# A routing chain moved into the last attention batch of a two-layer block, and the steps around it re-ordered

**Trace summary.** One profiled execution on the slowest core, in us unless ns is written; L12 is line 12 of the kernel. 1 busy time (PEld: TensorE's weight loads), 2 busy tenths in 40 slices (PEclk: granted clock), 3 DMA queues, 4 the chain that ended last, 5 costly groups with the idle time before them and its releaser, 6 DMA issues.

```text
span 1082.6 us, 14392 instructions
## 1 busy us (share of the span) xinstructions
PE 1026.4 (95%) x5218; PEld 831.1 (77%) x5218; DVE 506.4 (47%) x1391; ACT 479.9 (44%) x877; POOL 305.6 (28%) x432
## 2 busy tenths in 40 slices
PE   7989998897999999999999999999999999999996
PEld 4757776665778987886789878867898788788885
DVE  6567766746633362555333624553336245133311
ACT  1345442643544453445444544454445345443431
POOL 0025553311161154222611442225114422012111
PEclk9989998998999999999999999999999999999999
DMA  9930001641266365342663744436637544344540
GB/s 333 375 104 2 2 3 57 220 153 40 83 213 225 137 214 156 117 136 88 224 228 117 228 147 125 125 94 234 210 129 222 156 121 152 117 128 145 152 139 22
DMA packets 44276, 158.93 MB, mean 147 GB/s; under 512 B 6448, under 2 KB 6832, under 8 KB 43306
## 3 DMA queue, kind: packets, MB, share of 16 engines
q0 software_dynamic: 29952, 104.88, 31.1%
q1 hardware_dynamic: 10826, 40.63, 10.9%
q10 hardware_dynamic: 3424, 12.45, 2.9%
HBM read 138.01 MB, written 29.36 MB: 155 GB/s over the span
## 4 chain that ended last, share of the span: by engine, by line
PE 75%; DVE 7%; POOL 6%; ACT 4%; issue 4%; DMA 3%; DVEq 0%; POOLq 0%; ACTq 0%
PE psum L987 48%; POOL slots L2227 4%; PE psum L870 2%; DMA slot_rows<-slots 2%; PE psum L893 2%; PE psum L1064 2%; PE psum L1066 2%; PE psum L1065 2%; PE psum L1040 1%; PE psum L692 1%; PE psum L668 1%; PE psum L706 1%; PE psum L880 1%; PE psum L722 1%; PE psum L605 1%
## 5 line engine op out<-in xcount | busy, mean ns | idle before, releaser
L2214 POOL DMA_DIRECT2D mlp_pieces<-in_mlp x176 | 96.9, 557 | 446.6 <-PE psum L987 440.2
L987 PE MATMUL psum<-hidden_a_high,mlp_pieces 128*128 128x512 f32 x512 | 208.0, 406 | 5.3 <-DVE hidden_a_low L2059 5.3
L987 PE MATMUL psum<-hidden_b_high,mlp_pieces 128*128 128x512 f32 x512 | 202.9, 396 | 0.0
L987 PE MATMUL psum<-hidden_a_low,mlp_pieces 128*128 128x512 f32 x512 | 201.5, 394 | 0.0
L987 PE MATMUL psum<-hidden_b_low,mlp_pieces 128*128 128x512 f32 x512 | 199.7, 390 | 0.0
L2059 DVE TENSOR_TENSOR hidden_a_low<-hidden_a,hidden_a_high 128x512 fp32r<-128x512 f32 x128 | 88.2, 689 | 177.3 <-ACT hidden_a_high L1455 176.7
L2059 DVE TENSOR_TENSOR hidden_b_low<-hidden_b,hidden_b_high 128x512 fp32r<-128x512 f32 x64 | 44.3, 693 | 175.0 <-ACT hidden_b_high L1455 148.2
L987 PEld LDWEIGHTS psum<-hidden_a_high,mlp_pieces 128*128 128x128 f32 x512 | 97.3, 190 | 29.8 <-DVE hidden_a_low L2059 7.6
L987 PEld LDWEIGHTS psum<-hidden_a_low,mlp_pieces 128*128 128x128 f32 x512 | 97.4, 190 | 22.0 <-issue 2.6
L1472 ACT ACTIVATE hidden_a<-psum,mlp_scales 128x512 f32<-128x512 f32 x64 | 44.2, 690 | 156.4 <-PE psum L987 156.3
L987 PEld LDWEIGHTS psum<-hidden_b_high,mlp_pieces 128*128 128x128 f32 x512 | 96.2, 188 | 20.1 <-issue 0.8
(11 more groups left out here) (290 smaller groups left out, 1832.0 us busy)
## 6 DMA issues: line engine op xcount, KB each, us to landing
mlp_pieces<-in_mlp POOLq DMA_DIRECT2D x176, 512.0 KB
slots<-in_zeros SPq DMA_DIRECT2D x3, 3072.0 KB, 37.5
yrows<-expert_rows ACTq DMA_DIRECT2D x18, 512.0 KB, 2.7
mlp_piece_to_examine<-in_mlp SPq DMA_DIRECT2D x16, 512.0 KB, 4.4
slot_rows<-slots SPq DMA_DIRECT2D x15, 512.0 KB, 4.9
x_residual<-in_x SPq DMA_DIRECT2D x4, 1024.0 KB, 24.3
out<-x_residual SPq DMA_DIRECT2D x8, 512.0 KB
expert_in<-in_Wi SPq DMA_DIRECT2D x1, 2048.0 KB, 16.0
```

The costliest lines, as they stand in the source:

```text
L987: last = mm(o, a, b, start=(k == 0 and i == 0), stop=(k == n_k - 1 and i == len(parts) - 1))
L2214: pool.dma_start(mlp_ring[:, r % RING, :], d["mlp"][r % NCHECK]).then_inc(ring_in[r % RING], 16)
```

**Old kernel.**

| what | value |
|---|---|
| median of 3 runs | 1083.78 us (1083.14 to 1087.67) |
| the profiled execution: its time, its span | 1084.55 us, 1082.6 us |
| TensorE busy | 1026.4 us, 95% |
| VectorE, ScalarE, GpSimd busy | 506.4, 479.9, 305.6 us |
| 140 to 170 us: TensorE busy, granted clock | 25.07 of 30 us, 0.89 |
| 170 to 200 us | 27.61 of 30 us, 0.99 |
| 200 to 220 us | 16.46 of 20 us, 0.95 |
| 220 to 240 us | 18.57 of 20 us, 0.92 and 1.00 |
| 240 to 260 us | 13.39 of 20 us, 0.94 and 0.54 |
| 330 to 360 us (inside the MLP) | 30.00 of 30 us, 1.00 |

**Task.**

```python
x = x + tanh(g_xattn[0]) * xattn0(layernorm(x), ctx)   # both directions, gated sum; ctx has 77 rows
x = x + tanh(g_ffn[0])   * moe(layernorm(x))           # below
x = x + tanh(g_xattn[1]) * xattn1(layernorm(x), ctx)   # one projection W, relu, softmax over 77
x = x + tanh(g_ffn[1])   * mlp(layernorm(x))           # below

def moe(x):                       # 8 experts, top 2
    probs = softmax(x @ Wr)
    topk_p, topk_i = top_k(probs, 2)
    # each of the two chosen: (x @ Wi[e]) @ Wo[e], summed with topk_p as weights

def mlp(x):                       # ternary weights with a scale per output column
    h = silu(lin(x, w1)) * lin(x, w2)        # 256 -> 1024
    h = gelu(lin(h, h1)); h = gelu(lin(h, h2))   # 1024 -> 1024, exact gelu
    return lin(h, w3)                        # 1024 -> 256
```

**Patch.** The norm, transposes, high and low parts of the first dense group, and its router product, are placed between the sums of the last attention batch, in other PSUM banks; its logits are transposed behind the first expert product. The looks at the weight slices on ScalarE are spread anew: 16 up to the softmax of the last pass and 6 after it, with one before each of the first sums. In the last pass the second attention's steps come one or two expert products sooner; VectorE sums up the looks and normalises the MLP's first group before its last additions, and TensorE transposes that group before the weight flag's product. Memory fills move into earlier places. In the MLP, ranking and slot tiles come one chunk later, with two or three pairs of slot tiles in a chunk. GpSimd inverts the deviations of group 0 ahead of those of the last batch's second half.

```diff
 
+        def turn_bank(g, j):
+
+            return 4 + j % 2 if g == 0 else j % 2
+
+        def first_turn(g, j):
+
+            return g == 0 and j < 2
+
+        def route_bank(g):
+
+            return 6 if g == 0 else 0
...
         def pairs_at(c):
 
-            return (2 * (c - 2), 2 * (c - 2) + 1) if c >= 2 else ()
+            return {3: (0, 1), 4: (2, 3, 4), 5: (5, 6), 6: (7, 8, 9), 7: (10, 11)}.get(c, ())
...
+
+            def b_turn(g, s, tiles):
+                for j in tiles:
+                    pe.wait_ge(xn_r, NT + 1 + j + G * g)
+                    if first_turn(g, j):
+                        pe.wait_ge(e1_r, NT)
+                    else:
+                        pe.wait_ge(xT_r, NT - 1 + j + G * g)
+                    transposes(xn[:, s * G + j, :], turn_bank(g, j), tp)
+
+            def b_route_T(g, s):
+                pe.wait_ge(xT_r, NT + G + G * g)
+                if g == 0:
+                    pe.wait_ge(t2_v, B)
+                n = 0
+                for k in range(KC):
+                    for a, c in ((xTh, wrh), (xTl, wrh), (xTh, wrl)):
+                        last = mm(ps[0:E, route_bank(g), :], c[:, k, :], a[:, s, k, :],
+                                  start=(n == 0), stop=(n == 3 * KC - 1))
+                        n += 1
+                last.then_inc(rt_ps, 1)
...
                 a_sum(c - 1, 5)
                 if c < B - 1:
                     a_turn(c + 1, range(0, 4))
+                else:
+                    b_turn(0, 0, (0, 1))
                 a_sum(c - 1, 6)
                 if c < B - 1:
                     a_turn(c + 1, range(4, JT))
+                else:
+                    b_turn(0, 0, (2, 3))
                 a_sum(c - 1, 7)
+                if c == B - 1:
+                    pe.wait_ge(xT_r, NT + G)
                 a_probs_T(c)
+            b_route_T(0, 0)
             pe.wait_ge(ua_r, NT - JT)
             pe.wait_ge(ub_r, NT - JT)
...
 
-
...
                 for i in range(G * E // 2):
+                    if before is None and i < 2:
+                        pe.wait_ge(p1t_v, 2 * B - 1 + i)
+                        pe.wait_ge(p1l_v, 2 * B - 1 + i)
                     b_experts(g, s, i)
+                    if before is None and i == 0:
+                        b_route(0, None)
+                    if before is None and i == 2:
+                        pe.wait_ge(lg_r, 1)
                     if before is None and i % 2 == 0:
                         a_sum(B - 1, i // 2)
...
                         b_route(g + 1, g)
 
+            def d_turn(n):
+                for pair in range(2):
+                    pe.wait_ge(xn_r, XT0 + 2 * pair + 2 + G * n)
+                    transpose_pair(xd, pair, tp)
+
             def b_last_pass(g, s):
 
                 for i in range(G * E // 2):
                     b_experts(g, s, i)
-                    if i == 4:
+                    if i == 3:
                         pe.wait_ge(lg_r, ND)
                         c_turn(0)
+                    if i == 4:
+                        c_project(0)
                     if i == 6:
-                        c_project(0)
+                        c_scores_T(0, 0)
                     if i == 7:
-                        c_scores_T(0, 0)
-                    if i == 8:
                         c_scores(0)
-                    if i == 10:
+                    if i == 9:
                         c_probs_T(0)
-                    if i == 12:
+                    if i == 11:
                         c_attend(0, 0)
+                d_turn(0)
                 check_weights()
 
-            b_turn(0, 0, range(G))
-            b_route_T(0, 0)
-            b_route(0, None)
             b_pass(0, 0, None)
             pe.wait_ge(ua_r, NT)
             pe.wait_ge(ub_r, NT)
...
                                 if layer and c == HC - 1 and k == 1:
                                     last.then_inc(xd_free, 1)
                             last.then_inc(d2_ps, 1)
-                            if s is not None and layer == 0 and c == 0:
+                            if s is not None and layer == 0 and c == 1:
                                 r_rank(s)
                             if s is not None and layer == 1:
-                                if c == 1:
+                                if c == 2:
                                     columns = s_columns(s, 0)
                                     s_turn(s * PAIRS)
                                     s_turn(s * PAIRS + 1)
...
                 a_sum(c - 1, 5)
                 if c < B - 1:
                     a_turn(c + 1, range(0, 4))
+                else:
+                    b_high(0, 0, (0, 1))
                 a_normalise_probs(c, 1)
                 a_sum(c - 1, 6)
                 if c < B - 1:
                     a_turn(c + 1, range(4, JT))
+                else:
+                    b_high(0, 0, (2, 3))
                 a_sum(c - 1, 7)
                 a_probs_T(c)
+            b_logits(0)
+            b_exp(0)
 
...
 
-            def b_pass(g, s):
-
-                b_high(g, s, range(G))
-                b_logits(g)
-                b_exp(g)
-
-            b_pass(0, 0)
+            examine(range(0, 1))
             a_sum(B - 1, 0)
             b_high(1, 1, (0, 1))
+            examine(range(1, 2))
             a_sum(B - 1, 1)
             b_high(1, 1, (2, 3))
+            examine(range(2, 3))
             a_sum(B - 1, 2)
             b_logits(1)
-            examine(range(0, 2))
+            examine(range(3, 5))
             a_sum(B - 1, 3)
-            examine(range(2, 4))
+            examine(range(5, 7))
             a_sum(B - 1, 4)
-            examine(range(4, 6))
+            examine(range(7, 9))
             a_sum(B - 1, 5)
             b_exp(1)
-            examine(range(6, 7))
+            examine(range(9, 10))
             a_sum(B - 1, 6)
-            examine(range(7, 9))
+            examine(range(10, 12))
             a_sum(B - 1, 7)
-            examine(range(9, 13))
+            examine(range(12, 14))
             c_turn(0)
-            examine(range(13, 14))
             c_project(0)
+            examine(range(14, 15))
             c_scores_T(0, 0)
-            examine(range(14, 15))
+            examine(range(15, 16))
             c_exp(0)
-            examine(range(15, 16))
             c_probs_T(0)
             examine(range(16, NCHECK))
             act.wait_ge(fl_ps, 1)
-            act.activation(flag[:], ps[0:1, 1, 0:1], ACT.Copy).then_inc(fl_r, 1)
+            act.activation(flag[:], ps[0:1, 3, 0:1], ACT.Copy).then_inc(fl_r, 1)
 
 
...
             for e in range(5, E):
                 expert(e)
             kept_context()
+            dve.memset(lg[:, 0:2, :], FAR).then_inc(y_free, 1)
+            dve.memset(lg[:, 2:4, :], FAR).then_inc(y_free, 1)
+            dve.memset(want[:, 0:2, :], FAR).then_inc(y_free, 1)
+            dve.memset(want[:, 2:4, :], FAR).then_inc(y_free, 1)
             dve.wait_ge(zero_ready, 7)
...
                 if c < B - 1:
                     a_start(c + 1)
+                else:
+                    dve.wait_ge(r2_ps, 2 * B)
+                    b_norm(0, 0, range(G))
                 a_sum(c - 1, 4)
                 a_sub2char(c)
                 a_measure(c - 1, (2,))
                 a_sub2char_low(c)
                 a_sum(c - 1, 5)
+                if c == B - 1:
+                    b_low(0, 0, (0, 1))
                 a_measure(c - 1, (3,))
                 a_sum(c - 1, 6)
+                if c == B - 1:
+                    b_low(0, 0, (2, 3))
                 a_measure(c - 1, (4,))
                 a_sum(c - 1, 7)
-                a_measure(c - 1, (5,))
+                if c < B - 1:
+                    a_measure(c - 1, (5,))
                 a_probs_T(c)
-
-
-            def b_norm(g, s, tiles):
-                dve.wait_ge(tp, NT - G + G * g)
-                for j in tiles:
-                    normalise(G * g + j, xn[:, s * G + j, :])
-
-            def b_low(g, s, tiles):
-                for j in tiles:
...
+            b_route(0, 0)
+            a_measure(B - 2, (5, 6, 7))
+
...
@@ -1913,31 +1951,33 @@
                     b_add(g, s, m)
                     if m == 0:
                         c_norm(0)
+                    if m == 1:
+                        a_measure(B - 1, (6, 7))
+                    if m == 2:
+                        dve.wait_ge(fin, NT)
+                        st.mark(dve.memset(rlg[:], FAR))
+                        st.mark(dve.memset(rwant[:], FAR))
+                        for t in (Mz, M2, M4, Mc, t1, t2, t4, t8):
+                            st.mark(dve.memset(t[:], 0.0))
                     if m == 3:
+                        c_max(0)
                         b_measure(g, 0)
-                    if m == 4:
-                        c_max(0)
-                    if m == 6:
+                    if m == 5:
                         c_update(0)
                         c_stats(0)
-                check_weights()
-
```

(119 more changed lines are left out.)

32 lines of the change are left out of this document (removed).

**Predicted.** TensorE was taken to bound the kernel, unevenly where the change acts; gains of 4.9 + 1.5 + 2.5 + 0.5 less 1.5 gave about 8 us, so 1076 us, range 1069 to 1083 us.

**Outcome.** New time over old: 0.9846, so faster.

The changed kernel takes 1068.49 us (median of 4, 1067.14 to 1069.02) where the kernel before takes 1084.66 us: 16.2 us less. The ratio over the single executions is 0.9846, with a 95% interval of 0.9828 to 0.9864. The profiled execution spans 1066.3 us, before 1082.6 us, so the two traces differ by 16.3 us and can be laid side by side.

The account below looks back on a forecast made before the run.

Parts of the forecast that it names:

- the MLP part: Later slot chunk in the MLP: TensorE work only moves between places where it hardly waits, counted as 0.
- clock term: Time back from less lower-clock running: about 1.5 us for router products and transposes, perhaps 0.5 us at the MLP's first products.
- The routing chain: Between last attention batch and first dense pass: four TensorE waits, together 4.92 us, nearly all gained, plus about 1.5 us of clock.
- the 1.5 us put against it: Pass one: more weight slices on ScalarE and an earlier start against a busy VectorE may hand back about 1.5 us.
- The last pass: Before the MLP: VectorE's own idle time recovered as the update begins an expert product sooner, 2.5 us; clock perhaps 0.5 us.
- as long after the change: VectorE's chain from context update to low half sets the MLP's start and keeps its length, so TensorE's idling is not all recoverable.
- The 0.5 us of clock at the MLP's start: The MLP's first products run partly at the lower clock; a shorter wait gives perhaps 0.5 us.
- The way to the other side: Three pairs of slot tiles wait on evacuation, 2 us in six places; pass one stays bound by VectorE; end near 1090 us.

**Why the prediction was wrong.**

I forecast about 8 us less; it was 16.2 us. The direction held, the size did not. By medians the MLP part brought 8.7 us, the early routing 2.3 us and the last pass with its borders 5.5 us.

- **The main cause of the miss: the MLP part, counted as 0.** The prediction said that the later slot tiles only move TensorE work between places where it hardly waits, and it had no term for VectorE's ranking, which moves with them. The gain was not in TensorE's list but in VectorE's: in each of the three MLP groups in which a batch is routed, 2.2 us of maxima and match-and-replace stood ahead of the last low half (the low part of a hidden layer's output chunk) that TensorE needs. It waited 1.78 us there, and in two of the three groups then ran at a lower granted clock (0.51 and 0.63 in one) for some 3.5 us. With this part alone the kernel took 1076.31 us instead of 1084.97 us, 8.7 us less (7.7 us between the two traces of before and after). With this one VectorE call (maxima and match-and-replace) put back into the changed kernel it took 1073.46 us instead of 1068.49 us. The waits were in the trace, 1.8 us at the longest; I read them as single small waits and did not ask which of them the change removed. The opposite test, with the slot tiles early again and the ranking late, kept about two thirds of this part's gain: 1071.39 us, the loss being a wait for rows from memory.
- **A wait can cost more than its length.** In the kernel with that call put back, the same wait cost a group 2.8, 1.1 and 2.7 us, according to whether the clock fell behind it. The prediction had a clock term for the routing chain and the start of the MLP, and none elsewhere. The Trainium skill, "TensorE: Matmul & The Clock Gate", section "What's actually happening", says that the throttled state is the default and that activity releases it. The trace agrees for the release: behind the wait the granted clock was 0.51 and 0.63 in two stretches of 2 us, with TensorE busy throughout, and 1.00 in the next. The same page's section "Wait — 56ns, not 53.3ns?" gives 426.7 ns from start to start for 512 columns at the lower clock; the trace agrees with 0.43 us (498.21 to 498.63), and has about 0.23 us at full clock where the page has 215.7 ns.
- **The routing chain, counted at 4.9 us of waits and 1.5 us of clock.** These were won: TensorE was through the first group's router product and went on 7.05 us sooner. But the 1.5 us put against it for a busier ScalarE and VectorE were far too little: 5.7 us were given back before the second group's router product. What I had called a start "against a busy VectorE" was three tiles of statistics between the routing and the first sum (TensorE waits 2.56 us and then runs at a granted clock of 0.84, 0.50 and 0.80), and the looks at weight slices that now precede the gate's tanh on ScalarE. With the looks behind the tanh the kernel took 1065.66 us, and with the statistics ahead of the routing too 1063.37 us. The net worth of the early routing, with the last pass still the old one, was 2.3 us by medians (1076.31 less 1074.02 us), against the 4.9 us of the sum.
- **The last pass, counted at 2.5 us plus 0.5 us of clock.** It brought 5.5 us: with the old last pass put back the kernel took 1074.02 us instead of 1068.49 us. The reading that VectorE's chain sets the MLP's start held: TensorE's waits there are 6.61 us before and 5.38 us after, only differently split. But the chain is not "as long after the change": from the context update to the low half it took 10.3 us before and takes 12.3 us after. Missing from the sum were a wait of 2.59 us at the border of the two passes and one of 1.43 us for the softmax. The 0.5 us of clock at the MLP's start was not won in the traces: TensorE's low stretch there is longer after than before (a granted clock of 0.63 instead of 0.96 from 4 to 6 us behind the MLP's first product). I had looked at the end of the pass and not at its start.
- **The two misses in the first part cancelled.** The MLP's start moved by 8.6 us, and the terms for that part came to 8: 4.9 us net for the routing chain, where 2.3 were measured, and 3.0 us for the last pass, where 5.5 were. The agreement is luck.
- **The way to the other side** was three pairs of slot tiles in a chunk waiting for their evacuation. It did not come: the trace of the changed kernel has two waits of 0.4 us at most there. The late slots are needed: with the slot tiles a chunk earlier under the late ranking TensorE waited 4.0 us for rows from memory.

**What to carry to other kernels.**

When a diff moves small work of a helper engine, look up in the trace what stands directly behind it in that engine's list, and whether the bounding engine waits for that. Price each wait of TensorE with the stretch at the lower clock that may follow it: a full busy share can hide half of the loss, and the granted clock in narrow windows shows it. When a chain is moved to an earlier place, follow the in-order lists of the other engines to the next join; what waited in the shadow of the old gap now stands in the open.

**What the runs showed of the hardware.**

With VectorE's maxima and match-and-replace put back ahead of the last low half, three waits of the same 1.78 us at the same place of three like groups were followed by a granted clock of 0.65 and 0.50, of 1.00, and of 0.57 and 0.58. So the same idle time does not always lower the clock, and a group's cost varied by 1.6 us with it. In the kernel before it was the first of the three that was spared. The wait at the border of the two passes shows the same: 2.59 us in the kernel before, with 0.54 and 0.61 behind it, and 2.63 us with the old last pass put back, with 1.00 behind it. Why one is spared and another is not stays open. The times of single executions do not settle it either: they lay between 1071.91 and 1076.26 us with the three waits and between 1067.14 and 1069.02 us in the changed kernel, but spread as widely, 1075.11 to 1079.36 us, with the MLP part alone, which has no such wait in the MLP.
